# Moving the preparation of the 64-wide attention into the stages around it

### What is the reference?

```python
x = x + _L1_attn_ref(_layernorm(x), ...)          # 16-wide attention
x = x + _L1_ffn_ref(_layernorm(x), ...)           # 64-wide attention and mixture of experts
# inside _L1_ffn_ref, on its own x:
h = _rms(x, ln_w)                                 # x * rsqrt(mean(x*x) + 1e-5) * ln_w
q, k, v = h @ wq, h @ wk, h @ wv                  # per head of 64; q, k rotated by position
attn = softmax(causal(q k^T / 8)); x = x + (attn v) @ wo
h = _rms(x, ff_ln_w); top 4 of 16 experts of each row, weighed and summed: moe
return x + moe                                    # and outside: x + that
```

### What does the change do?

Sequence 0 is normalised (slots 116 to 120), turned (slot 121) and prepared (slots 123 to 134) within the 16-wide attention, whose slots end at 137. Sequences 1 to 3 are normalised between the first rounds of the sequence before them, and turned in the seventh round. The two arrays of sums start as `x` and as `xn` with the attention added, where one was their sum and the other zeros.

```diff
-        def prologue(pieces):
-            ops = []
-            for t in range(TB + 1):
...
+        def lead_in(kind, slot):
+
+            tile, rest = divmod(slot - {"qkv": 123, "high": 125, "low": 126, "turn_qk": 127}[kind], 2)
+            if kind == "turn_qk":
+                return [(kind, 0, 2 * tile + rest)] if 0 <= tile < TB else []
+            return [(kind, 0, tile)] if rest == 0 and 0 <= tile < TB else []
+
+        NORMS = {116: ("statistics", "deviation"), 118: ("normalised", "squares", "deviation of squares"), 120: ("rows",)}
+        ROOTS = {117: 0, 119: 1}
+        TURN_X = 121
+        ROUND_NORMS = {0: ("statistics", "deviation"), 2: ("normalised",), 3: ("squares", "deviation of squares"), 5: ("rows",)}
+        ROUND_ROOTS = {1: 0, 4: 1}
+
+        def between(rnd):
+
+            return rnd // G64 + 1, rnd % G64
+
+        def turned_round(it):
+
+            return it // G64 + 1 if it % G64 == 6 and it // G64 + 1 < B else None
...
         # SyncE
-            sync.wait_ge(m5["zero"], 1)
-            sync.dma_start(y_rows[1].rearrange("(t p) d -> p t d", p=P), zeros[:, None, :].to_broadcast([P, NT + 1, D])
-                           ).then_inc(m5["y_in"], 16)
+            for i, (first_sum, src) in enumerate((((n1["y"], TB * B), x), ((a2.sem["yb"], 2 * TB * ROUNDS), xn))):
+                sync.wait_ge(*first_sum)
+                sync.dma_start(y_rows[i][0:B * S, :].rearrange("(t p) d -> p t d", p=P), src[:]).then_inc(m5["y_in"], 16)
+                sync.dma_start(y_rows[i][B * S:B * S + P, :], src[:, 0, :]).then_inc(m5["y_in"], 16)
...
         # GpSimd
-            pool.wait_ge(a2.sem["yb"], 2 * TB * ROUNDS)
-            for t in range(NT):
-                nc.gpsimd.tensor_tensor(x[:, t, :], x[:, t, :], xn[:, t, :], ALU.add).then_inc(x_sum, 1)
...
         # VectorE
+            def wide_norm(b, step):
+
+                tiles, rows = range(TB * b, TB * b + TB), slice(TB * b, TB * b + TB)
+                first = 3 * NT + 2 * TB * b
+                if step == "statistics":
+                    v.wait_ge(n1["y"], TB * b + TB)
+                    for t in tiles:
+                        vch.inc(nc.vector.bn_stats(st[:, t, :], x[:, t, :]))
+                elif step == "squares":
+                    v.wait_ge(xn_all, first + TB)
+                    for t in tiles:
+                        vch.inc(nc.vector.bn_stats(st[:, t, :], xn[:, t, :]))
+                elif step in ("deviation", "deviation of squares"):
+                    vch.wait(v)
+                    for t in tiles:
+                        vch.inc(nc.vector.bn_aggr(mv[:, t, :], st[:, t, :]))
+                    vch.wait(v)
+                    if step == "deviation":
+                        nc.vector.tensor_scalar(var[:, rows], mv[:, rows, 1], 1e-5, None, ALU.add).then_inc(ln_var, 1)
+                    else:
+                        vch.inc(nc.vector.tensor_tensor(std[:, rows], mv[:, rows, 0], mv[:, rows, 0], ALU.mult))
+                        vch.wait(v)
+                        nc.vector.scalar_tensor_tensor(var[:, rows], std[:, rows], 1e-5, mv[:, rows, 1], ALU.add,
+                                                       ALU.add).then_inc(ln_var, 1)
+                else:
+                    v.wait_ge(ln_std, wide_root(b, step == "rows"))
+                    vch.inc(nc.vector.reciprocal(rstd[:, rows], std[:, rows]))
...
+            def turned_h(b, at):
+
+                v.wait_ge(a2.sem["xT_ps"], DC * b + 1)
+                nc.vector.tensor_scalar(hT[b][:, 0, :], bank[at], lnw[:, 0:1], None, ALU.mult).then_inc(a2.sem["xT_dve"], 1)
...
+                    for step in NORMS.get(slot, ()):
+                        wide_norm(0, step)
+                    if slot == TURN_X + 1:
+                        v.wait_ge(ld_l1, 16 * 10)
+                        turned_h(0, 3)
+                    wide(lead_in("qkv", slot - 1), 0, 0)
+                    wide(lead_in("low", slot), 0, 0)
...
             narrow()
-            v.wait_ge(n1["y"], TB * B)
-
-            dve_norm(v, 3, 1e-5)
-            dve_norm(v, 4, 1e-5, xn, hn, rms=True)
-            v.wait_ge(ld_l1, 16 * 10)
-            turned_x(a2.sem, wide_xT, lnw)
-            wide(prologue(2), 0, 0)
+
             wide(a2.windows["first"], 0, 0)
+            norms_between(0)
             for rnd in range(1, ROUNDS - 1):
                 wide(a2.windows["steady"], rnd, rnd % 2)
+                norms_between(rnd)
...
         # ScalarE
+            def root(b, second):
+
+                rows = slice(TB * b, TB * b + TB)
+                act.wait_ge(ln_var, wide_root(b, second))
+                nc.scalar.activation(std[:, rows], var[:, rows], ACT.Sqrt).then_inc(ln_std, 1)
...
         # TensorE, in the scores of a round
+                        if turned_round(it) and a in (1, 3):
+                            if a == 3:
+                                pe.wait_ge(at.sem["xT_dve"], turned_round(it) + 1)
+                            turn_h(turned_round(it), a // 2, MBANK)
```

More of the change, by code:

```diff
@@ L139, in two_layers @@
         slopes = sem("slopes")
-        x_sum = sem("x_sum")
         fw_chain, fw_done = sem("fw_chain"), sem("fw_done")
@@ L256, in two_layers @@
         most_probs = wugT[:].rearrange("p c n -> p (c n)").rearrange("p (u n) -> p u n", n=S)
-        def shared_buffers(n_turned):
-            return region.take(n_turned, S), region.take(S), region.take(2, 320), region.take(2, 320), region.take(4, S)
         second = ctx.enter_context(ExitStack())
@@ L275, in two_layers @@
         n_onT = region.take(2, 2, S)
+        n_mx = operands("narrow_mx", 2 * TB * P).rearrange("p (k t n) -> p k t n", k=2, t=TB)
         n_max = con[:, cols("lag")][:, 0:64].rearrange("p (s k t e) -> p s k t e", s=4, k=2, t=TB)
@@ L288, in two_layers, with floats @@
         second = ctx.enter_context(ExitStack())
+        def floats(name, n):
+            return Region(second.enter_context(nc.sbuf_tensor(name, [P, n], F32)))
         wide_q = operands("wide_q", 2 * R64 * S).rearrange("p (u h n) -> p u h n", u=2, h=R64)
-        wide_k = operands("wide_k", 4 * S).rearrange("p (u h n) -> p u h n", u=2, h=2)
-        region = Region(second.enter_context(nc.sbuf_tensor("attn2", [P, 10 * S + 512 + 1280 + 4 * S + 512 + DC * B * S], F32)))
-        wide_bufs = shared_buffers(10)
+        region = floats("attn2_over_q", 8 * S)
+        wide_probs, wide_onT = region.take(4, S), region.take(S)
+        wide_k = [operands(f"wide_k{u}", 2 * S).rearrange("p (h n) -> p h n", h=2) for u in range(2)]
         wide_x = operands("wide_x", 2 * (R64 + 2) * P).rearrange("p (u n) -> p u n", u=2)
+        region = floats("attn2", DC * S + 1280 + 512 + 10 * S + (B - 1) * DC * S)
+        hT = [region.take(DC, S)]
+        wide_t1, wide_t2 = region.take(2, 320), region.take(2, 320)
         wide_v = region.take(2, TB, HD64)
-        wide_xT = region.take(DC, B * S)
+        wide_bufs = region.take(10, S), wide_onT, wide_t1, wide_t2, wide_probs
+        hT += [region.take(DC, S) for _ in range(1, B)]
+        h_row = xnT[:].rearrange("p c n -> p (c n)").rearrange("p (t d) -> p t d", d=D)
+        LEAD_BANKS, LEAD_MBANK = (5, 3), 7
         class Attention:
             names = ("xT_ps", "xT_dve", "xT_act", "qkv_ps", "rope", "yb", "sum", "hi", "qk", "m_ps", "m_sb", "s_ps",
-                     "max", "exp", "inv", "norm", "t_ps", "pt_dve", "pt_act", "v", "pv", "o_sb", "y_ps")
+                     "max", "exp", "inv", "norm", "t_ps", "pt_dve", "pt_act", "pv", "o_sb", "y_ps")
             def __init__(self, name, quads, hd, causal, bufs, n_turned, pieces, behind, schedule):
@@ L349, in sbank, with ybank @@
                 return SBANK[unit % 2]
-            def ybank(self, kind, a):
+            def ybank(self, kind, a, n=1):
+                if kind == "qkv" and n == 0:
+                    return bank[LEAD_BANKS[a % 2]]
                 order = [(k, e) for k, _d, e in self.windows["steady"] if k in ("qkv", "project")]
@@ L392, in projection_bank @@
         def projection_bank(n, t):
-            return N_MBANK if n + 1 < B else (3, 4, 5, N_MBANK)[t]
+            return N_MBANK if n + 1 < B else (0, 1, 2, 0)[t]
         WIDE = {0: [("turn", -1, 8)],
@@ L469, in two_layers @@
         m_y = xnT[:].rearrange("p c n -> p (c n)").rearrange("p (u d) -> p u d", d=D)
-        zeros = wqkv1T[:, 0, 0:D]
         hot = Region(sb("routes", [P, 7 * NT * E + 2 * NT * 8 + 4 * NT * TOPK + 6 * E + NT + 2 * TILES]))
@@ L495, in two_layers @@
                                           "idx", "h_in", "y_in", "xT_ps", "xT", "u_ps", "s", "a", "aT_ps", "aT", "y_ps", "y",
-                                          "zero", "back", "sum")}
+                                          "sum")}
         m_in = [sem(f"m5_in{i}") for i in range(8)]
@@ L635, in _ @@
             rows = lambda a, b: a[S * b:S * b + S, :].rearrange("(t p) d -> p t d", p=P)
+            sync.wait_ge(m5["y_in"], 64)
             for i in range(2):
@@ L740, in _ @@
```

(156 more changed lines are left out.)

4 lines of the change are left out of this document (removed).

### What did one profiled run look like?

How to read it: one execution, slowest core, us unless ns; L and a number is a source line. 1 busy time by engine, 2 the same in 40 slices (tenths; PEclk the granted TensorE clock), 3 DMA queues, 4 the chain that set the end, 5 groups by cost and what they waited for, 6 DMA issues and landing times.

```text
span 1953.8 us, 31878 instructions
## 1 busy us (share of the span) xinstructions
PE 1730.1 (89%) x10386; PEld 1161.3 (59%) x10386; DVE 1265.5 (65%) x3888; ACT 1058.8 (54%) x2852; POOL 930.2 (48%) x1169
## 2 busy tenths in 40 slices
PE   7997999688988469999999999999999975899994
PEld 4665788333333247777777777777776764455552
DVE  5667454378888657778777787777877759222222
ACT  5443433257676246666666666667666641344441
POOL 7995000123310035555555555555555543588884
PEclk9998999689999789999999999999999976899997
DMA  5000200000100100000000000000000027355557
GB/s 164 1 2 1 65 1 1 0 1 1 44 1 1 46 0 2 1 1 1 1 1 1 2 1 1 1 2 1 2 1 2 1 84 263 59 85 82 83 83 172
DMA packets 61057, 61.66 MB, mean 32 GB/s; under 512 B 12641, under 2 KB 57825, under 8 KB 60897
## 3 DMA queue, kind: packets, MB, share of 16 engines
q0 software_dynamic: 15360, 20.98, 6.7%
q1 hardware_dynamic: 45536, 38.65, 6.1%
HBM read 40.48 MB, written 19.14 MB: 31 GB/s over the span
## 4 chain that ended last, share of the span: by engine, by line
PE 63%; DVE 15%; ACT 9%; issue 7%; POOL 4%; DMA 1%; SPq 0%; POOLq 0%; DVEq 0%; ACTq 0%
PE banks L1891 9%; PE banks L1851 7%; PE banks L1882 6%; PE banks L1873 5%; PE banks L1861 5%; PE banks L1991 3%; PE banks L2071 3%; PE banks L1903 2%; POOL wdT L764 2%; PE banks L1687 2%; PE banks L1920 2%; DVE con L1140 2%; PE banks L1978 2%; POOL y_rows L778 2%; DVE wide_x L1111 1%
## 5 line engine op out<-in xcount | busy, mean ns | idle before, releaser
L1851 PE MATMUL banks<-wide_k,wide_q 128*128 128x512 f32 (+3 forms) x1024 | 308.2, 383 | 4.6 <-DVE con L1091 1.9
L1473 ACT ACTIVATE wugT<-wugT,con 128x512 f32<-128x512 f32 (+1 forms) x256 | 170.5, 667 | 126.8 <-DVE con L1091 126.6
L696 POOL TENSOR_TENSOR wugT<-wugT,con 128x512 f32<-128x512 f32 (+1 forms) x256 | 232.8, 934 | 2.3 <-DVE con L1063 2.2
L707 POOL TENSOR_TENSOR attn<-attn 128x320 f32<-128x320 f32 x128 | 111.3, 870 | 234.8 <-DVE attn L1051 234.8
L1091 DVE CUSTOM_DVE_ANT_0 wugT<-banks,wide_mask 128x512 f32<-128x512 f32 (+1 forms) x256 | 158.2, 618 | 94.3 <-PE banks L1851 87.9
L1851 PEld LDWEIGHTS banks<-wide_k,wide_q 128*128 128x128 f32 x1024 | 166.8, 190 | 71.0 <-issue 24.2
L1891 PE MATMUL banks<-late,attn 128*128 128x384 f32 x512 | 189.6, 493 | 2.0 <-DVE attn L1056 1.2
L1140 DVE TENSOR_REDUCE con<-banks 128x1 f32<-128x512 f32 x256 | 163.4, 680 | 35.5 <-PE banks L1933 35.4
L1873 PE MATMUL banks<-attn 128*64 128x256 f32 x1280 | 173.2, 392 | 0.0
L1299 DVE TENSOR_TENSOR late<-late,banks 128x256 f32<-128x256 f32 x80 | 33.7, 421 | 197.5 <-ACT late L1606 181.3
L2071 PE MATMUL banks<-w,late 128*128 x320 | 158.1, 617 | 2.4 <-ACT late L1596 1.7
(11 more groups left out here) (302 smaller groups left out, 4009.9 us busy)
## 6 DMA issues: line engine op xcount, KB each, us to landing
w<-in_L_ffn_w_dram SPq DMA_DIRECT2D x32, 256.0 KB, 6.2
late<-in_L_ffn_w_dram SPq DMA_DIRECT2D x16, 256.0 KB, 6.3
y_rows<-wqkv1T SPq DMA_DIRECT2D x1, 2176.0 KB, 9.3
x<-in_L_attn_x_dram SPq DMA_DIRECT2D x4, 512.0 KB, 8.0
late<-in_L_ffn_wq_dram SPq DMA_DIRECT2D x2, 1024.0 KB, 7.1
late<-in_L_ffn_wo_dram SPq DMA_DIRECT2D x1, 2048.0 KB, 8.3
h_rows<-wugT SPq DMA_DIRECT2D x1, 2048.0 KB, 7.0
y_rows<-x SPq DMA_DIRECT2D x1, 2048.0 KB, 12.7
```

Of the source, the lines that this page charges most:

```text
L696: nc.gpsimd.tensor_tensor(p, p, rinv[:, m:m + 1].to_broadcast([P, n]), ALU.mult).then_inc(at.sem["norm"], 1)
L1473: nc.scalar.activation(at.prob(m)[:, 0:n], at.prob(m)[:, 0:n], ACT.Exp, bias=negmax[:, m:m + 1], scale=-1.0, accum_out=rowsum[:, m:m + 1]) ...
L1851: ins = nc.tensor.matmul(sbank[:, 0:keys], wide_q[:, side, i, qcols], wide_k[:, side, w, 0:keys], start=(w == 0), stop=(w == 1))
```

### How fast was the old version?

| | |
|---|---|
| time, median of 3 runs | 1962.91 us (1959.98 to 1965.24) |
| the profiled execution's own time | 1955.62 us |
| its span in the profile | 1953.8 us |
| TensorE (PE) busy | 1730.1 us, 89% |
| VectorE (DVE) busy | 1265.5 us, 65% |
| ScalarE (ACT) busy | 1058.8 us, 54% |
| GpSimd (POOL) busy | 930.2 us, 48% |
| chain that ended last | PE 63%, DVE 15%, ACT 9%, issue 7%, POOL 4% |

### What happened to the run time?

| | before | after |
|---|---|---|
| median | 1962.79 us (1959.98 to 1965.24, 4 runs) | 1918.58 us (1917.21 to 1921.55, 4 runs) |
| the profiled execution's own time, its span | 1955.62 us, 1953.8 us | 1917.21 us, 1914.2 us |

The account below looks back on a forecast made before the run. At the boundary a serial chain, one engine at a time, was the limit; in the 64-wide rounds TensorE was busy 78.55 of 80 us. 40 − 18 + 3 = 25 us gained gave 1938 us, range 1921 to 1954.

Parts of the forecast that it names:

- The boundary: From 16-wide attention's end to first 64-wide scores: nearly all 54.2 us go, tail 12 us longer, 2 us left; 40 gained.
- The rounds: the step that failed: 64-wide rounds, sequences 1 to 3: half the norms' VectorE time stalls TensorE, 14 us with tables; 18 with transposes.
- The tables: In the 64-wide rounds: each root makes ScalarE change its table and back, 1.28 us each, within the 14 us.
- The end: At the kernel's end: the adds of GpSimd fall away, gaining about 3 us.
- The sum: Whole kernel: 40 − 18 + 3 = 25 us gained, giving 1938 us.
- The strongest way to the other side: Blocks between 64-wide rounds stall TensorE full length, 16-wide tail grows 25 us: about 1980 us; chance of slower 0.06.

### Why was the prediction too cautious?

The main cause of the measured outcome: the boundary between the two attentions, where 54.3 us passed between the last sum of the one and the first scores of the other, is gone (0.05 us), and what was put in its place costs little: about 13 us at the end of the 16-wide attention (17 in a second pair of profiles) and 3.6 us in the 64-wide rounds. The first 64-wide scores start at 673.2 instead of 713.7 us. With sequence 0's preparation moved alone behind the 16-wide attention again they start at 697.2, and the kernel takes 1942.91 us: by the medians hiding that serial chain is worth 24 us, the rest of the change, above all deferring the other three sequences, some 18 to 20.

Point by point:

- **The boundary.** The forecast was that nearly all of the 54.2 us would go, the 16-wide tail would grow by 12 us and 2 us would be left: 40 us. It was 40.5, with the tail 13.7 us later, 1.1 of that from far ahead of it. This was right in its mechanism: VectorE's idle time there was enough for the work, and the tail still grew. The 12 us were an estimate with no sum behind them, so that they came this close is in part luck; in the second pair of profiles the tail grew by about 17 us.
- **The rounds: the step that failed.** The forecast took "about half" of the norms' VectorE time as TensorE stalls, 14 us with the changes of ScalarE's table, and 4 us for the transposes. The transposes took 3 x 1.12 us. The stalls were nil: rounds with a block have 27.27 us like those without, to 0.03 us. (There are four blocks for each sequence, not the five of the forecast: the scaling of the turned rows stands within the round with the transposes.) The half came from VectorE's mean share (62.13 of 80 us), which says how much free time there is but not where. VectorE's longest idle stretch, 1.96 us, lies between the last maximum of a round and the first of the next, because TensorE does other products there first, and the blocks (1.3 to 2.3 us) were put into exactly that stretch. With added work there, blocks up to 2.0 us were free and 5.3 us cost 2.6. With three of the four blocks of each sequence behind the ninth score unit of a round instead, each cost 1.4 to 1.6 us, 13.6 us for the nine of them: about the price that the forecast had paid, which would have been near the truth for another place.
- **The tables.** Each root makes ScalarE load a table of 1.28 us, and another one behind it. The rounds beside a root have 27.26 to 27.27 us, so it costs them nothing either; that the exponentials behind them are not needed at once is argued from the order of a round, not tried. In the changed kernel, ScalarE around a root between two rounds:

```profile
728.21 0.60 ACT L1529 ACTIVATE attn<-banks 128x512 f32<-128x512 f32 x1 [0.19 <-PE banks L1909]
...
728.82 1.28 ACT L1496 ACT_TABLE_LOAD   x1
...
730.12 0.20 ACT L1496 ACTIVATE std<-var 128x4 f32<-128x4 f32 x1
...
730.34 1.28 ACT L1514 ACT_TABLE_LOAD   x1
...
731.63 0.72 ACT L1514 ACTIVATE wugT<-wugT,con 128x512 f32<-128x512 f32 x1
```

  From one activation's end to the next exponential's start, 2.8 us hold both loads and the root, and the round with it has 27.27 us. The Trainium skill, page "ScalarE: Activation LUTs", section "What ACT_TABLE_LOAD costs", gives 1283 ns for the load and 1380 ns more for a drain with every switch. The trace agrees with the load and shows no such drain here.
- **The end.** 3 us were forecast from the adds of GpSimd that fall away, and 2.8 were gained. From the first statistics of the last norm to the first product with `wg` it takes 12.2 us instead of 15.0 (12.0 to 12.2 in all five profiles with the change). Of VectorE's small steps there two took 0.65 us beside GpSimd's adds, and each takes 0.18 us now; the scaling of the 16 row tiles took 5.78 us and now takes 4.29. Which of it is owed to the adds and which to one step fewer was not tried apart.
- **The sum.** With no stalls in the rounds the forecast's own terms give 40 - 4 + 3 = 39 us, and the pair of profiles shows 39.6. That accounts for 14 of the 19 us by which the forecast fell short; the other 5 lie between this pair and the medians. Second profiles of both kernels were 34.8 us apart, with executions of one kernel up to 10.7 us apart in their spans, so the cause of these 5 us stays open.
- **The strongest way to the other side,** stalls of full length and a tail longer by 25 us, did not come about: the blocks did not stall TensorE at all.

### What carries over to other kernels?

When work moves to an engine that isn't the limit, price it by the stretch in which that engine waits for the limiting one at the place where the work goes, read from the timeline of one round, and not by the engine's mean share: the same block cost 0.0 us at the end of a round and 1.4 to 1.6 us in its middle. A serial chain of small steps in which every engine waits for another is the first thing to hide behind the stage ahead, even if that stage grows: 36.9 us that stood open were hidden for a tail longer by 13 to 17 us. A row of doses in otherwise equal rounds gives the whole curve of cost from one execution.

### What did the runs show of the hardware that was not expected?

A stall can cost more than its length. With 3.4 us of VectorE work in the middle of a round TensorE waited 1.51 us at its longest, and behind that its granted clock was 0.50, the lower of its two levels (1.2 of 2.4 GHz), over a stretch of 6 us in which it was busy 5.79; the round grew by 5.29 us, where 2.7 us of work had cost 2.10 at full clock. The open boundary showed the lower clock too: with sequence 0 prepared alone ahead of the first scores, TensorE's mean granted clock there was 0.57. In the last 16 us ahead of the first scores it was 1.00 once the chain was hidden, but 0.82 in the last 18 us of a second execution of the same kernel. The Trainium skill, page "TensorE: Matmul & The Clock Gate", section "Part 1: The HAM clock gate (the "warmup" mystery)", says that "the default state is throttled, and activity releases the throttle"; the traces agree, with 0.50 and 0.57 behind or in the waits and 0.98 in the 8 us of work that follow the stretch at 0.50.
